# Four graph layers on one core: node tiles ordered by group count, last node stage moved into the last edge loop

## The chip, the cores and the metric

The kernel runs on one core of a Trainium2 chip. The metric is the device time of one execution in microseconds (us). The core has five engines that run beside each other, each with its own in-order queue: TensorE (PE, with its weight loads PEld), VectorE (DVE), ScalarE (ACT), GpSimd (POOL) and SyncE (SP), which here only issues transfers. Engines wait for each other through semaphores.

## What is computed

2048 nodes with 512 features, 32768 edges sorted by destination, all float32. Four layers follow each other, each added to its input and normalised over the features:

```python
x = LN(x + segment_sum(edge_weight * (x @ W0.T)[dst], src))                  # layer 0
m = segment_sum(relu(x[src] + edge_attr_64 @ W_e + b_e), dst)                # layer 1
x = LN(x + silu(BN(silu(BN(((1+eps)*x + m) @ W1 + b1)) @ W2 + b2)))
x = LN(x + tensor_product_layer(x, edge_attr_4, edge_attr_8, src, dst))      # layer 2
h = x @ W_self.T + (segment_sum(x[src], dst) / max(deg, 1)) @ W_neigh.T + bias
x = LN(x + (LN(h) * gamma + beta))                                           # layer 3
```

BN normalises over the nodes, LN over the features.

## The kernel before

**Tiles.** Nodes lie in NT = 16 tiles of 128. Edges are binned by the tile of their destination, and each bin is padded to groups of 256 edges, that is NG = 144 groups, two edge tiles of 128 each (ST = 288 edge tiles). A loop turn handles U = 16 edge tiles: 18 turns. Layer 0 uses groups of one tile, binned by source: 272 tiles in 17 turns.

**Setting up.** `bins` on DVE (called once for the destinations, then once for the sources) counts edges per bin, ranks each edge in its bin and packs the bin of every group into `bin_d` or `bin_s`. After the first call POOL scatters the edge rows to their slots in memory with 256 indirect transfers (`scatter`, L482) while DVE goes on with the second call. POOL then goes straight on to the gathers of layer 0, and SP loads rows for the small network of layer 2 only after the last scatter has landed. In the background PE projects x (`nodes0`, with `counts(1)` in its middle) and then places the layer 0 edges (`place0`).

**An edge layer.** For each edge tile POOL gathers 128 node rows by an indirect transfer into one of eight buffers `gath`, DVE makes a one-hot matrix, PE multiplies the two into a bank, and DVE adds the bank of a group to the row of the accumulator that `bin_registers` names. In layer 3 (`sums(3, ...)`) DVE also adds the one-hots to `seen`, from which the degrees come; POOL may be eight tiles ahead of PE, DVE's one-hots four, and PE three groups ahead of DVE's additions.

**Node stage of layer 1.** After the dense layers, `act1` applies Silu piece by piece (64 pieces of 128x128), `back1` turns a node tile back on PE, DVE adds it to x and takes the moments; when all 16 tiles are done comes one square root for all, and then a second pass: `norm1` normalises each tile twice (for PE into `gath`, and in place), `uturn` turns it, `keep1` and `up1` copy it and multiply it, and SP stores it to `nodes_2`. After that come two leftover pieces of the small network and the edges of layer 2.

**Node stage of layer 2.** ACT copies each accumulator row (`copy2`), PE turns it (8 pieces) and multiplies (8 products), DVE adds, takes moments and normalises; SP stores `nodes_3`. Then SP loads `w3`, bias, gamma and beta, and DVE waits for these before the first one-hot of layer 3.

**Layer 3.** In turns 1 to 16 an aside (`own3`) turns x of one node tile and multiplies it by W_self (4 turns and 4 products among the 16 edge tiles), and DVE keeps the result. When all edges are done the node stage runs over the 16 tiles: `turn3`, product with W_neigh (L1381), `sum3`, moments, `normed3` on ACT, gamma on POOL (L557), `residual3`, moments, `output3` on ACT, store by SP.

The order of work on each engine is written out by hand: what an engine does next is what its program has next.

Of the kernel before, what the change touches and what calls it, by code (L numbers as in the profile page):

```python
# [17 lines left out]
F32 = mybir.dt.float32  # L18
# [6 lines left out]
P = 128  # L25
# [58 lines left out]
def half3(n, first):  # L84

    return max(1, 2 * n) if first else min(2 * n + 3, 2 * NT)
# [14 lines left out]
def build(nc, a):  # L101
    ctx = ExitStack()
    with ctx:
# [35 lines left out]
        bin_d = sb("bin_d", [P, NG // 4], I32)  # L139
        idx = sb("idx", [P, 2, H8], I32)  # L140
# [60 lines left out]
        y_in = dense0[:, 4:6, :].rearrange("p a (t c) -> p (a t) c", c=NY)  # L201
        gcmp = [acc[:, 8192:8192 + NG * NT].rearrange("p (g b) -> p g b", b=NT),
# [43 lines left out]
        dn = [sb(f"dn{k}", [P, 8, P], F32, s2d) for k in range(2)]  # L246
        dnT = [sb(f"dnT{k}", [P, 8, P], F32, s2d) for k in range(2)]
        dz = [wbuf[:, 5632 + D * k:5632 + D * (k + 1)] for k in range(2)]
        z3, t3, r3, y3 = ([gath[2 * k], gath[2 * k + 1]] for k in range(4))
        st3 = sb("st3", [P, 4, 6], F32, s2d)  # L250
        mv3 = sb("mv3", [P, 4, 2], F32, s2d)
        std3 = sb("std3", [P, 4], F32, s2d)
        sc3 = sb("sc3", [P, 4], F32, s2d)
        sh3 = sb("sh3", [P, 4], F32, s2d)
# [31 lines left out]
        w3 = wbuf[:, 0:4096].rearrange("p (k n) -> p k n", k=8)  # L286
        bias3, gamma3, beta3 = (wbuf[:, 4096 + D * k:4096 + D * (k + 1)] for k in range(3))

        own = acc[:, NT * D:2 * NT * D].rearrange("p (n d) -> p n d", d=D)
# [4 lines left out]
        def mlp_weights(load, to, name):  # L294
# [4 lines left out]
            for e in range(2):  # L299
                load(to.m2[64 * e:64 * e + 64, 64 * e:64 * e + 64], a["L2_gnn_W_mlp2"], name)  # L300
                load(to.m3[64 * e:64 * e + 64, 64 * e:64 * e + 64], a["L2_gnn_W_mlp3"], name)

# [4 lines left out]
        def _(sp):  # L307
# [101 lines left out]
            def up(i):  # L409
                for s in range(2):  # L410
                    n = i * 2 + s
                    sp.wait_ge(sem("L1_ub"), n + 1)
                    gate(sp)
                    sp.dma_start(table[1][bass.ds(n * P, P), :], gath[s][:, :]).then_inc(sem(f"L1_st{s}"), 16)

            turns(sp, NT // 2, up)
# [14 lines left out]
            sp.wait_ge(sem("mlp_st"), 64 * HALVES)  # L431
            with sp.Fori(1, TURNS - 1) as i:
                stack2(i)
            stack2(TURNS - 1)


            def nodes3(i):
                for s in range(2):
                    n = i * 2 + s
                    sp.wait_ge(sem("x_norm"), 2 * NT + n + 1)  # L440
                    gate(sp)
                    sp.dma_start(table[2][bass.ds(n * P, P), :], x_res[:, bass.ds(n, 1), :]).then_inc(sem("L2_st"), 16)

            turns(sp, NT // 2, nodes3)
            sp.wait_ge(sem("L2_mm"), NT)
            load(w3, a["w3"].rearrange("(k p) n -> p k n", p=P), "s_dense")
            for k, name in enumerate(("bias", "gamma", "beta")):
                load((bias3, gamma3, beta3)[k], a[name], "s_dense")

            for n in range(NT):  # L450
                sp.wait_ge(sem("L3_y"), n + 1)
                sp.dma_start(a["out"][n * P:n * P + P, :], y3[n % 2][:, :]).then_inc(sem(f"L3_st{n % 2}"), 16)
            for s in range(2):
                sp.wait_ge(sem(f"L3_st{s}"), 16 * (NT // 2))
# [3 lines left out]
        def _(pool):  # L458
# [89 lines left out]
            pool.wait_ge(sem("L2_hs"), 1)  # L548
# [12 lines left out]
        def _(act):  # L561
# [279 lines left out]
            def keep1(i, ss):  # L841
                at_n = ahead(i, ss, 2, NT // 2)
                if at_n is None:
                    return
# [66 lines left out]
            def copy2(i, ss):  # L911
                at_n = ahead(i, ss, 2, NT // 2)
                if at_n is None:
                    return
# [956 lines left out]
```

## Time and profile before

| | |
|---|---|
| three runs | 2712.83, 2715.50, 2715.62 us, median 2715.5 us |
| the profiled execution | 2714.32 us, span 2712.4 us, granted clock 0.96 |
| busy share of the span | PE 87%, PEld 52%, DVE 75%, ACT 48%, POOL 61% |
| instructions | 49621 |
| a gather from `nodes`, issue to landing | 3.6 us, median of 864 |

The profile's page gives the busy time of each engine; its timeline gives instructions in order of time with the idle time ahead of them and what ended it; the chain of waits goes back from the last instruction to what released each. "PEclk" is the TensorE clock granted, where 1.00 is 2.4 GHz and 0.50 is 1.2 GHz.

### The profile page before, as it was taken

What the parts mean: (1) busy time and instruction counts of PE and PEld (TensorE: products, weight loads), DVE (VectorE), ACT (ScalarE), POOL (GpSimd) and SP (SyncE); (2) the same over time, 40 slices, a digit from 0 to 9 for tenths busy, and PEclk for the clock granted to TensorE, in tenths of its full rate; (3) what the DMA queues carried; (4) which work ended last, traced back from release to release, by engine and by line L of the source; (5) the groups of instructions that cost most, each with busy time, mean ns of one, the idle gap of its engine ahead of it and who ended that gap; (6) DMA issues with size and microseconds to landing.
All of it is one profiled execution on the core that took longest, in us unless ns stands there. A gap on an engine that the chain in (4) does not pass through costs nothing.

```text
span 2712.4 us, 49621 instructions
## 1 busy us (share of the span) xinstructions
PE 2373.4 (87%) x9340; PEld 1414.7 (52%) x9340; DVE 2041.9 (75%) x5269; ACT 1299.8 (48%) x3440; POOL 1645.9 (61%) x1731
## 2 busy tenths in 40 slices
PE   1977729999939999989997899999999977999987
PEld 0466614444426666644444677777777773333333
DVE  7599928878779999962105599999999965666648
ACT  1488823333246666551325677777777650101005
POOL 4777777777757666630002577777777616777742
PEclk9999959999969999999997899999999998999999
DMA  9422248888857777760000544544445326777751
GB/s 315 117 61 60 66 151 283 287 288 289 270 168 221 217 217 218 216 116 0 0 0 29 163 146 146 153 142 145 147 147 151 113 77 214 203 204 204 204 113 63
DMA packets 222538, 428.77 MB, mean 158 GB/s; under 512 B 100368, under 2 KB 102032, under 8 KB 222352
## 3 DMA queue, kind: packets, MB, share of 16 engines
q0 software_dynamic: 99072, 308.37, 39.0%
q1 hardware_dynamic: 117184, 109.56, 12.9%
q10 hardware_dynamic: 6224, 10.20, 1.1%
q8 instruction: 21, 0.34, 0.1%
q14 instruction: 37, 0.30, 0.0%
HBM read 363.65 MB, written 62.13 MB: 157 GB/s over the span
## 4 chain that ended last, share of the span: by engine, by line
PE 39%; DVE 20%; issue 11%; DMA 7%; DVEq 4%; ACT 2%; POOL 2%; SPq 0%; POOLq 0%; ACTq 0%
PE bank L1112 8%; PE bank L1118 6%; DMA gath<-nodes,idx 5%; PE bank L1211 4%; PE bank L1198 4%; PE bank L1179 3%; DVE dot L1718 3%; DVE acc L1746 3%; DVE dot L1713 3%; PE bank L1089 2%; DVE msg L1612 2%; DVE prod L1723 2%; PE bank L1292 1%; PE bank L1153 1%; PE bank L1354 1%
## 5 line engine op out<-in xcount | busy, mean ns | idle before, releaser
L495 POOL DMA_INDIRECT gath<-nodes,idx x576 | 563.4, 978 | 232.2 <-issue 133.0
L535 POOL DMA_INDIRECT gath<-nodes,idx x288 | 294.4, 1022 | 214.2 <-PE bank L1296 83.0
L891 ACT ACTIVATE scaled<-wbuf,slot 128x128 f32<-128x128 f32 x1152 | 364.2, 387 | 0.4 <-POOL wbuf L524 0.4
L482 POOL DMA_INDIRECT slots_by_dst<-stage_d,drow x256 | 274.3, 1072 | 115.0 <-issue 74.4
L1118 PE MATMUL bank<-gath,wbuf 128*128 128x512 f32 x576 | 295.6, 619 | 51.5 <-DVE wbuf L1511 27.0
L495 POOL DMA_INDIRECT gath<-projected,idx x272 | 261.4, 961 | 85.6 <-issue 61.2
L1294 PEld LDWEIGHTS bank<-prod,scaled 128*128 128x128 f32 x1728 | 238.4, 192 | 138.8 <-issue 138.8
L1292 PE MATMUL bank<-prod,scaled 128*128 128x512 f32 x576 | 294.6, 593 | 0.0
L1112 PE MATMUL bank<-gath,small 128*128 128x512 f32 x544 | 263.4, 602 | 10.6 <-DVE small L1508 4.4
L1528 DVE TENSOR_TENSOR acc<-acc,bank 128x512 f32 x272 | 186.8, 687 | 94.4 <-PE bank L1112 80.8
L1294 PE MATMUL bank<-prod,scaled 128*128 128x128 f32 x1728 | 239.7, 275 | 0.0
L1179 PE MATMUL bank<-msg,oh 128*128 128x512 f32 x432 | 220.5, 592 | 0.5 <-ACT msg L738 0.5
L1069 PE MATMUL bank<-of_tile,of_lane 128*128 128x272 f32 x1024 | 169.3, 307 | 56.0 <-ACT of_lane L637 55.5
L1118 PEld LDWEIGHTS bank<-gath,wbuf 128*128 128x128 f32 x576 | 96.4, 190 | 220.3 <-issue 191.5
L738 ACT ACTIVATE msg<-msg 128x512 f32<-128x512 f32 x216 | 136.4, 631 | 149.3 <-DVE msg L1612 149.3
L887 ACT ACTIVATE dot<-gath,slot 128x128 f32<-128x128 f32 x288 | 115.1, 400 | 187.0 <-DVE prod L1723 186.5
L1153 PE MATMUL bank<-we_hi,rowT 128*128 128x512 f32 x288 | 195.8, 680 | 9.7 <-DVE msg L1612 8.1
L1612 DVE TENSOR_TENSOR msg<-bank,gath 128x512 f32<-128x512 f32 x288 | 196.1, 681 | 10.5 <-PE bank L1154 7.0
L524 POOL TENSOR_SCALAR wbuf<-iota,slot 128x128 f32<-128x128 f32 x288 | 181.2, 629 | 9.4 <-PE bank L1296 0.2
L1746 DVE TENSOR_TENSOR acc<-acc,bank 128x512 f32 x288 | 183.1, 674 | 3.2 <-PE bank L1296 2.8
L1069 PEld LDWEIGHTS bank<-of_tile,of_lane 128*128 128x128 f32 x1024 | 140.5, 188 | 85.5 <-DVE of_lane L1465 56.5
L1112 PEld LDWEIGHTS bank<-gath,small 128*128 128x128 f32 x544 | 96.2, 191 | 129.9 <-issue 97.1
(244 smaller groups left out, 4902.9 us busy)
## 6 DMA issues: line engine op xcount, KB each, us to landing
acc<-slots_by_dst SPq DMA_DIRECT2D x70, 320.0 KB, 4.7
last_parts<-hidden SPq DMA_DIRECT2D x36, 512.0 KB, 3.9
gath<-nodes,idx POOLq DMA_INDIRECT x864, 3.6
slots_by_dst<-pad_d SPq DMA_DIRECT2D x1, 11520.0 KB, 35.2
hidden<-last_hi SPq DMA_DIRECT2D x72, 128.0 KB
hidden<-last_lo SPq DMA_DIRECT2D x72, 128.0 KB
stage_d<-in_edge_attr SPq DMA_DIRECT2D x32, 256.0 KB
nodes<-gath SPq DMA_DIRECT2D x32, 256.0 KB, 2.0
```

What stands on the lines that cost most here:

```text
L482: pool.indirect_dma_start(slots_d, bass.IndirectOffsetOnAxis(ap=drow[:, h, k:k + 1], axis=0), stage_d[:, h, k, :], None).then_inc(sem(f"s_ ...
L495: pool.indirect_dma_start(gath[k][:, :], None, source, bass.IndirectOffsetOnAxis(ap=idx[:, h, k:k + 1], axis=0))\
L535: pool.indirect_dma_start(gath[k][:, :], None, table[1], bass.IndirectOffsetOnAxis(ap=idx[:, h, k:k + 1], axis=0))\
L891: nc.scalar.activation(scaled[j % 4][:, m, :], oh2[:, k, :], ACT.Copy, scale=y[:, m:m + 1])\
L1069: ins = nc.tensor.matmul(bank[value][:, 0:ST0], of_lane[j % 4][:, value, :], of_tile[j % 4][:, :], start=isinstance(i, int) and i == 0 and ...
L1112: nc.tensor.matmul(bank[j % 4][:, :], oh[:, k, :], gath[k][:, :], start=True, stop=True)\
L1118: nc.tensor.matmul(bank[j // 2 % 4][:, :], oh[:, k, :], gath[k][:, :], start=j % 2 == 0, stop=j % 2 == 1)\
L1179: nc.tensor.matmul(bank[4 + j // 2 % 2][:, :], oh1[:, j % H8, :], msg[j % 4][:, :], start=j % 2 == 0, stop=j % 2 == 1).then_inc(sem("L1_se ...
L1292: nc.tensor.matmul(bank[b][:, :], o[:, 0, :], q[:, 1:5, :], start=first, stop=last)
L1294: nc.tensor.matmul(bank[2 + b][:, P * m:P * m + P], o[:, 1 + m, :], q[:, 0, :], start=first and m == 0, stop=False, skip_group_check=True)
L1612: v.tensor_tensor(msg[j % 4][:, :], bank[j % 4][:, :], gath[k][:, :], ALU.add).then_inc(sem("L1_add"), 1)
L1746: ins = v.tensor_tensor(at, at, bank[2 * part + b][:, :], ALU.add)
```

## The change

Four things.

1. `bins` ranks the 16 node tiles by number of groups, smallest first, lays the groups out in that order, and keeps the tile at each rank (`rank_d`, `rank_s`). A register loaded from that table (`ranked`) names the tile wherever a stage goes by rank.
2. The node stage of layer 1 is one written-out pass. Silu works on 16 pieces of 128x512 ahead of it; the square root comes for four tiles at a time; each tile is normalised once, in place, five steps after it was summed.
3. The node stage of layer 2 no longer copies accumulator rows; `acc` is cleared once 8 tiles are turned. W_self, bias and beta are loaded at the start of the layer 2 edges; W_neigh and gamma after turn 0 of layer 3.
4. The node stage of layer 3 runs rank by rank in the edge turns 3 to 17: turn i handles rank k = i - 3, at fixed places among the 16 edge tiles. Sorted smallest first, rank k is complete after at most 9(k+1) groups, and 8(k+3) are done by then. Rank 15 comes after the last edge. Both halves of the layer (x and neighbour sum) are multiplied in the turn; gamma moves from POOL to DVE, and the first normalisation from ACT to DVE.

```diff
 # bins (DVE), called twice
-                step(v.tensor_tensor_scan(gend[:, :], grp[:, :], grp[:, :], 0.0, ALU.add, ALU.bypass))
+                step(v.scalar_tensor_tensor(size_key, grp[:, :], float(NT), iota_b, ALU.mult, ALU.add))
+                step(v.tensor_tensor(rank_le, expand(size_key, 1, NT), expand(size_key, 2, NT), ALU.is_le))
+                step(v.tensor_tensor(rank_tmp, rank_le, expand(grp[:, :], 1, NT), ALU.mult))
+                step(v.tensor_reduce(gend[:, :], rank_tmp, AX.X, ALU.add))
...
+                step(v.tensor_reduce(rank_of, rank_le, AX.X, ALU.add))
+                step(v.tensor_tensor(rank_le, expand(rank_of, 1, NT), expand(iota[:, 1:NT + 1], 2, NT), ALU.is_equal))
+                step(v.tensor_tensor(rank_tmp, rank_le, expand(iota_b, 1, NT), ALU.mult))
+                step(v.tensor_reduce(ordered, rank_tmp, AX.X, ALU.add))
+                step(v.tensor_copy(bin_at_rank[:, :], ordered))
+                step(v.tensor_tensor(rank_tmp, rank_le, expand(grp[:, :], 1, NT), ALU.mult))
+                step(v.tensor_reduce(gend[:, :], rank_tmp, AX.X, ALU.add))
+                step(v.tensor_tensor_scan(rank_end, gend[:, :], gend[:, :], 0.0, ALU.add, ALU.bypass))
...
-                step(v.tensor_tensor(gcmp[turn], expand(gend[:, :], 1, groups), expand(iota[:, 0:groups], 2, NT), ALU.is_le))
+                step(v.tensor_tensor(gcmp[turn], expand(rank_end, 1, groups), expand(iota[:, 0:groups], 2, NT), ALU.is_le))
+                step(v.tensor_tensor(gcmp[turn], gcmp[turn], expand(next_bin, 1, groups), ALU.mult))
 # node stage of layer 1, PE
+            for n in range(NT + 6):
+                if n < NT:
+                    back1(n)
+                if 5 <= n < NT + 5:
+                    uturn(n - 5)      # waits for x_norm of tile n - 5
+                if n >= 6:
+                    up1(n - 6)
 # node stage of layer 1, DVE
+            for n in range(NT):
+                dve.wait_ge(sem("L1_btr"), n + 1)
+                v.tensor_tensor(x_res[:, n, :], x_res[:, n, :], bank[n % 2][:, :], ALU.add).then_inc(sem("L1_z"), 1)
+                dve.wait_ge(sem("L1_z"), n + 1)
+                step(v.bn_stats(nst[:, n, :], x_res[:, n, :]))
+                v.bn_aggr(nmv[:, n, :], nst[:, n, :]).then_inc(sem("L1_mv"), 1)
+                if n % 4 == 0 and n > 0:
+                    inverse1(n // 4 - 1)
+                if n >= 5:
+                    normed1(n - 5)
+            inverse1(NT // 4 - 1)
+            for n in range(NT - 5, NT):
+                normed1(n)
 # layer 3, PE, called ahead of edge tile j of turn i
+            def node3(i, j):
+                k = i - 3
...
+                if j == 2:
+                    own_turn3(k)
+                if j == 3:
+                    sum_turn3(k, 4)
+                if j == 4:
+                    degree3(k)
+                if 6 <= j < 10:
+                    neighbours3(k, j - 6)
+                if j == 10:
+                    pe.wait_ge(sem("L3_rdeg"), k + 1)
+                if 10 <= j < 14:
+                    self3(k, j - 10, 0, 7)
 # layer 3, ACT, turn i
+                idx3(i, 1)
+                if started:
+                    n = ranked(mybir.EngineType.Activation, rank_d, k)
+                    own_copy3(k, n)
+                    sum_copy3(k, n)
+                    own_turned3(k, 0)
+                    turned3(k, 4)
+                if not isinstance(i, int) or i >= 4:
+                    root3(k - 1, 1)
+                    output3(k - 1)
                 idx3(i, 2)
...
+                if started:
+                    root3(k, 0)
 # layer 3, DVE, after the one-hot of place j
+                if j == 1 and before:
+                    residual3(k - 1)
+                if j == 3 and started:
+                    n = ranked(mybir.EngineType.DVE, rank_d, k)
+                    v.tensor_tensor(x3, x_flat[:, bass.ds(n * D, D)], beta3, ALU.add)
+                if j == 4 and started:
+                    degree3(k)
+                if j == 6 and before:
+                    shift3(k - 1)
+                if j == 14 and started:
+                    sum3(k, 7)
```

`sum3` is now four DVE instructions (divide by degree and add bias, add the other product, stats, aggregate), `residual3` five (reciprocal, subtract mean times gamma, scale and add x, stats, aggregate). In the last turn PE also begins rank 15 (`own_turn3`, two products); after it, in program order, DVE has `residual3(14)`, x plus beta, `shift3(14)`, `degree3(15)`, `sum3(15)`, `residual3(15)`, `shift3(15)`, and ACT has `root3(14, 1)`, `output3(14)`, and only then `sum_copy3(15)`.

## Rows read from the trace of the kernel before

**Rows 1.** Busy time by stretch: the edges of layer 3, then its tail.

```profile
2250.00:2624.30 374.30, 345.07 (x768) 129.76 (x768) 225.10 (x605) 33.65 (x100) 273.05 (x280) 0.99 0.71 196
2624.30:2712.40 88.10, 71.09 (x225) 37.37 (x224) 60.14 (x164) 41.06 (x80) 20.33 (x16) 0.87 0.13 48
```

**Rows 2.** Timeline of DVE while POOL scatters.

```profile
43.62 4.43 DVE L1403 TENSOR_TENSOR acc<-hi_f,iota 128x4096 f32<-128x4096 f32 x1
...
107.25 4.69 DVE L1439 TENSOR_TENSOR acc<-gend,iota 128x4352 f32<-128x4352 f32 x1
```

**Rows 3.** Timeline of POOL in the same stretch.

```profile
43.74 5.13 POOL L482 DMA_INDIRECT slots_by_dst<-stage_d,drow  x1 [0.30 <-issue]
...
57.84 0.95 POOL L482 DMA_INDIRECT slots_by_dst<-stage_d,drow  x1 [0.30 <-issue]
...
108.36 4.41 POOL L482 DMA_INDIRECT slots_by_dst<-stage_d,drow  x1 [0.30 <-issue]
```

**Rows 4.** Timeline of PE, node stage of layer 1.

```profile
1466.94 1.11 PE L1223 MATMUL bank<-ident,gath 128*128 128x128 f32 x4 [0.35 <-ACT gath L832]
...
1482.07 0.85 PE L1237 MATMUL bank<-ident,gath 128*128 128x128 f32 x3
1482.71 1.71 PE L1252 MATMUL bank<-wup,gath 128*128 128x128 f32 x8
...
1484.71 1.06 PE L1252 MATMUL bank<-wup,gath 128*128 128x128 f32 x8
```

**Rows 5.** PE's busy time and granted clock in two windows there.

```profile
1464.00:1468.00 4.00, 3.15 (x12) 0.50 0.00 0
...
1480.00:1484.00 4.00, 4.00 (x21) 0.50 0.10 36
```

**Rows 6.** Timeline of DVE there.

```profile
1472.72 0.68 DVE L1675 TENSOR_TENSOR x_res<-x_res,bank 128x512 f32<-128x512 f32 x1
1473.43 0.69 DVE L1677 BATCH_NORM_STATS2 nst<-x_res 128x6 f32<-128x512 f32 x1
...
1478.11 0.55 DVE L1695 TENSOR_SCALAR x_res<-x_res,nmv,nstd 128x512 f32<-128x512 f32 x1
```

**Rows 7.** Timeline of ACT: Silu of 128x512, then the node stage of layer 1.

```profile
1330.69 11.38 ACT L808 ACTIVATE acc<-acc,bshift,bscale 128x512 f32<-128x512 f32 x16
...
1448.31 24.73 ACT L832 ACTIVATE gath<-hT,bshift,bscale 128x128 f32<-128x128 f32 x64
1473.06 1.28 ACT L839 ACT_TABLE_LOAD   x1
...
1504.93 0.60 ACT L859 ACTIVATE gath<-bank 128x512 f32<-128x512 f32 x1 [0.93 <-DMA nodes<-gath]
```

**Rows 8.** The chain of waits between layers 2 and 3.

```profile
2234.36 15.19 DMA wbuf<-in_beta
```

**Rows 9.** Gathers of layer 3 on POOL, grouped by line.

```profile
L495 POOL DMA_INDIRECT gath<-nodes,idx x288 | 280.7, 975 | 108.5 <-issue 55.2 <-PE bank L1118 41.7 <-DMA nodes<-x_res 11.6
```

**Rows 10.** Timeline of PE: edges of layer 3, then its tail.

```profile
2255.81 10.38 PE L1118 MATMUL bank<-gath,wbuf 128*128 128x512 f32 x23
...
2626.57 6.10 PE L1373 MATMUL bank<-ones_r,seen 128*128 128x2 f32 x32
...
2638.65 0.60 PE L1364 MATMUL bank<-ident,acc 128*128 128x128 f32 x4
2639.08 3.60 PE L1381 MATMUL bank<-wbuf,dnT 128*128 128x512 f32 x8
```

**Rows 11.** Timeline of DVE: start of an edge turn, then the tail.

```profile
2433.11 0.48 DVE L1511 TENSOR_SCALAR wbuf<-iota,slot 128x128 f32<-128x128 f32 x2 [0.87 <-issue]
...
2638.96 0.75 DVE L1810 SCALAR_TENSOR_TENSOR gath<-bank,rdeg,acc 128x512 f32<-128x512 f32 x1 [5.71 <-PE bank L1381]
```

**Rows 12.** The last two instructions of ACT.

```profile
2707.59 0.29 ACT L983 ACTIVATE std<-mv,eps_ln 128x1 f32<-128x1 f32 x1 [2.34 <-DVE mv L1804]
2708.32 0.81 ACT L997 ACTIVATE gath<-gath,sh,sc 128x512 f32<-128x512 f32 x1 [0.43 <-DVE sh L1827]
```

More of the change, by code:

```diff
@@ L434, in _ @@
             stack2(TURNS - 1)
[L437 to L448, printed above, removed]
-            for n in range(NT):
[L451 to L454, printed above, removed]
+            for n in range(NT):
+                sp.wait_ge(sem("x_norm"), 2 * NT + n + 1)
+                sp.dma_start(table[2][n * P:n * P + P, :], x_res[:, n, :]).then_inc(sem("L2_st"), 16)
+            sp.wait_ge(sem("L3_seg"), U)
+            load(w_neigh, a["w3"].rearrange("(k p) n -> p k n", p=P)[:, 4:8, :], "s_dense")
+            load(gamma3, a["gamma"], "s_dense")
+            with sp.Fori(0, NT) as k:
+                n = ranked(mybir.EngineType.SP, rank_d, k)
+                sp.wait_ge(sem("L3_y"), k + 1)
+                sp.dma_start(a["out"][bass.ds(n * P, P), :], y3).then_inc(sem("L3_st"), 16)
+            sp.wait_ge(sem("L3_st"), 16 * NT)
         @block.gpsimd
@@ L852, in up1 @@
[L852 to L861 removed]
+                nc.scalar.activation(gath[6 + n % 2][:, :], bank[2 + n % 2][:, :], ACT.Copy).then_inc(sem("L1_uT"), 1)
@@ new lines, in up1 @@
+            def up1(n):
+                act.wait_ge(sem("L1_umm"), n + 1)
+                wait(act, sem(f"L1_st{n % 2}"), n // 2 * 16)
+                nc.scalar.activation(gath[n % 2][:, :], bank[4 + n % 2][:, :], ACT.Copy, scale=P ** -0.5).then_inc(sem("L1_ub"), 1)
+            for piece in range(16):
+                silu2(piece)
+            for n in range(4, NT + 6):
+                if n % 4 == 0 and n <= NT:
+                    root1(n // 4 - 1)
+                if 5 <= n < NT + 5:
+                    keep1(n - 5)
+                if n >= 6:
+                    up1(n - 6)
@@ L1012, in _ @@
+            turns(act, TURNS, edges3, first=FIRST3)
+            root3(NT - 2, 1)
+            output3(NT - 2)
+            sum_copy3(NT - 1, ranked(mybir.EngineType.Activation, rank_d, NT - 1))
+            turned3(NT - 1, 6)
+            root3(NT - 1, 0)
+            root3(NT - 1, 1)
             output3(NT - 1)
@@ L1239, in uturn, with up1 @@
                 ins.then_inc(sem("L1_utr"), 1)
+            def up1(n):
+                s = n % 2
+                pe.wait_ge(sem("L1_uT"), n + 1)
+                wait(pe, sem("L1_ub"), n - 1)
+                for m in range(4):
+                    ins = nc.tensor.matmul(bank[4 + s][:, P * m:P * m + P], gath[6 + s][:, P * m:P * m + P],
+                                           wup[:, min(m, 1), :], start=True, stop=True)
+                ins.then_inc(sem("L1_umm"), 1)
             pe.wait_ge(sem("s_wup"), 32)
```

512 lines of the change are left out of this document (219 added, 293 removed).

## The prediction, made before the changed kernel was run

> **What bounds the kernel now.** I read the page first, then busy time by stretch, the chain of waits, and the timelines of the stages that the diff touches. In the rows by stretch the numbers after the length are the busy time of PE, PEld, DVE, ACT and POOL, then the granted clock.
>
> The edges of layer 3 last 374.3 us for 288 edge tiles, 1.30 us each [rows 1]. POOL's gathers take 0.975 us and some 0.28 us passes between two (280.7 busy, and issue time besides the waits) [rows 9], so POOL alone asks for 1.25 us per tile, 360 us in all. PE is busy for 345 us of the same stretch, DVE for 225, ACT for 34 [rows 1]. The tail after the last edge is 88.1 us, with every engine waiting for another. Between layer 2 and layer 3 the chain is one transfer of 15.2 us, beta behind the weights [rows 8]. While POOL scatters, its queue is the chain, and its transfers stand still when DVE runs a long instruction: one takes 5.13 us where DVE's L1403 takes 4.43, another 4.41 where L1439 takes 4.69 [rows 2, 3]; undisturbed ones take 0.95. The node stage of layer 1 runs from 1448.3 to 1505.5, that is 57.2 us from the first Silu to the last copy of ACT [rows 7].
>
> **Setting up: +8 us.** DVE gets two kinds of new work: about a dozen instructions of 16x16 elements in each call (estimated at 0.45 us each: 1.1 ns an element as in L1439 [rows 2], and some 0.15 for the instruction) and a second pass over the group table, 2304 elements in the first call (4.69 x 2304/4352 = 2.5 us) and 4352 in the second (4.7 us). Three of the small ones stand ahead of the rows for the scatter: it starts 1.3 us later. DVE itself has cover: in the first call it then waits for PE's counts, and placing ends long before the scatter does. But the multiplications read two tensors in SBUF, as the two instructions that stopped POOL did [rows 2, 3]. In the first call the pass falls on POOL's first transfers and pushes the later long ones after them: 3.5 us with the late start. In the second call L1439's twin stops POOL for 4.41 - 0.95 = 3.5 us or up to its whole 4.7; I take 4.0. Small ones together 0.5. All of it passes on, since POOL gathers for layer 0 right after the scatter. Bounds: 1.3 (nothing stands still) and 11 (each pass counts in full).
>
> The Trainium skill (SBUF — State Buffer, Who interferes with whom) says that tensor_tensor with both inputs in SBUF contends with GpSimd's reads, but infers that it leaves descriptor generation alone. By that inference the second call would cost nothing and setting up 1.3 us. The trace differs: L1439 is such an instruction.
>
> **Node stage of layer 1: +29 us.** The written-out pass saves ACT work (16 Silus of 0.71 us, against 24.7 us [rows 7]) and DVE's second normalisation. But look at the order on PE: back1(n), uturn(n-5), up1(n-6), and then back1(n+1). uturn(n-5) waits for normed1(n-5), which DVE issues at the end of its step n; and DVE's step n+1 waits for back1(n+1), queued behind uturn(n-5) and up1(n-6). So from step 5 on PE and DVE alternate. DVE's step: 0.71 + 0.73 + 0.10 + 0.55 = 2.1 us [rows 6]. PE's: 0.15 to start, 0.85 for uturn, 1.55 for up1, 1.11 for back1 = 3.65 us at half clock [rows 4]; at full clock 0.15 + 0.45 + 0.9 + 0.6 = 2.1. Which clock? In this stage PE is granted 0.50 while busy for 3.15 of 4.00 us, and still while busy for all of 4.00 [rows 5]; in the new loop it would work for 3.5 of 5.8 us, less than that, so half clock. Then: Silu pieces from 1448.3, first back at 1451.1, steps 0 to 4 of 1.55 us end at 1460.1; the first square root comes after 16 Silus and a table load (1448.3 + 11.4 + 1.3 + 0.5 = 1461.5); step 5 ends at 1463.8, step 6 (without up1) at 1468.0, steps 7 to 15 take 9 x 5.8 = 52.2 and two reciprocals 0.4: 1520.6. Then the last four tiles: up1(9), a copy, square root and reciprocal ahead of the next normalisation 4.7; five pairs of uturn and up1, the first 4 us of them at half clock, 8.3; the last copy 0.6: 1534.2, against 1505.5. Bounds: +13 at full clock, +33 if the pairs too stay at half. What follows (two pieces of the small network) is unchanged and starts that much later.
>
> **Node stage of layer 2 and the start of layer 3: -11.6 us.** ACT's first copy goes (estimated at 1.1 us, twice the 0.60 of a copy half its size [rows 7], less its fixed part); after it PE's turns and products and DVE's step stay as they are, and PE has no idle time between them now, so the rest of the copies was hidden. DVE no longer waits for the weights, but PE now waits for the first gather, which is now issued as the transfer of beta starts, at 2234.4, and lands under its cover [rows 8]: 1.1 earlier for the copy, with 1.3 to issue and 3.8 to land (3.6 is the median in the table above), PE starts at 2238.4 where it had 2250.0.
>
> **Edges of layer 3: +53 us.** A turn of 16 tiles costs POOL 20.0 us [rows 9]. PE needs 0.89 us per tile when it doesn't wait (10.38 us for 23 halves [rows 10]), 14.2 a turn; the aside added 0.44 + 3.44 before (issue to issue in [rows 10]), and now is 2 x (0.44 + 3.44) + 0.38 for the degree (6.10 / 16): 22.3 us. So from turn 3 PE, not POOL, is the slower. And the asides wait. DVE's sum3 at place 14 takes some 2.6 us (0.75 + 0.7 + 0.7 + 0.2 and the gaps [rows 6, 11]); root3 on ACT stands at the end of its turn and waits for it; behind root3 are, on ACT, idx3, a register load and own_copy3; and PE's own_turn3 at place 2 waits for that. Counted from the end of tile 13: DVE 0.9 (its two additions for tile 13, estimated from 0.68 for 512 elements [rows 6]) + 0.25 + 2.6 = 3.7; ACT 0.35 for the root [rows 12], 0.3 for the indices, 0.5 to 0.9 for the register (DVE's two take 0.87 with the rest of a loop turn [rows 11]), 0.6 to copy: 5.6; PE is there after four tiles, 3.5. It stands still for 2.2 us in each turn: 24.5. DVE: 225.1 / 18 = 12.5 us a turn [rows 1] - 1.4 + some 7.3 new + 0.9 for its register = 19.3, so it has slack. Sum: three turns at 20.0, one at 22.5, 13 at 24.5, the last 26.7 with the start of rank 15: 60 + 22.5 + 318.5 + 26.7 = 427.7 against 374.3. Bounds: no wait at all 22.3 a turn (-29), a DVE that comes late in each turn 26 (+20). The transfers that move in (W_neigh and gamma, 1.25 MB on SP) fall in turn 1, two turns ahead of their use.
>
> **Tail: -58.6 us.** After the last tile: residual3(14) 2.7, x plus beta 1.2, shift 0.4, output3(14) 0.8, register 0.5 and copy 0.6 on ACT, turn and copy 1.4, products 1.7 + 3.4 behind it (twice that if PE has fallen to half clock in 7 idle us, as I expect: +5.5), sum3 2.6, root, residual3, root, shift 4.0, output 0.8 [rows 12], then 3.3 to the end as now (2709.1 to 2712.4): with the last addition 0.9, 29.5 against 88.1 [rows 1].
>
> **Sum.** 8 + 29 - 11.6 + 53.4 - 58.6 = +20.2 us on the profiled execution's 2714.3 us, which is 1.2 below the median shown: 2735.7. I predict 2735 us.
>
> **Rivals.** (a) As summed, 2735, own range 2717 to 2753: chance 0.43. (b) The other sign: ACT gets its copy out before PE comes to place 2, so PE never stands in layer 3: 13 x 2.2 = 28.6 less, 2706. It decides when root3 plus register and copy end within 3.5 us of tile 13; against it stands sum3, which by itself ends at 3.7. For it: ACT is nearly idle, and DVE may be earlier than I count. 0.20. (c) TensorE gets full clock in the layer 1 loop: 9 x 1.55 + 2.5 = 16.5 less, 2718. Speaks for it: in the present stage the clock did rise in the end; against it: it rose behind the window in which PE had no gap at all, and the new loop has a gap in each step [rows 5]. 0.10. (d) DVE bounds layer 3: if its asides cost 26 us a turn with late one-hots (PE can be only four tiles past them), 13 x 1.5 = 20 more, 2755. 0.17. (e) Setting up costs 1.3 only, or the tail keeps full clock: 2728. 0.10. That the sort does nothing for order is excluded: rank k always needs no more than 9(k+1) groups.
>
> **Numbers.** About 0.2% (5 us) is what a measurement can tell from no change: 2710 to 2721. Slower: nearly all of (a), (d), (e), 0.66; same: (c) and edges of (a), 0.13; faster: (b), 0.21. The range 2700 to 2759 reaches to (b) and to (d).
>
> **What would show it.** Right: the scatter's last transfer starts some 8 us later, with transfers of over 4 us beside L1439's successor; back1, DVE's step and uturn alternate in steps of 5.8 us at 0.50; the last copy of that stage 29 us later relative to its first Silu; no transfer between layers 2 and 3 in the chain; own_turn3 waits some 2 us for ACT in each turn; turns of 24.5 us; 30 us from the last edge to the end. Wrong: steps of 4.3 us, turns of 22.3 or 26 us, or a scatter that starts and ends as before.

## The result, and the profile after

The changed kernel takes 2741.3 us (median of four runs, 2736.9 to 2745.9), the kernel before beside it 2715.6 us (2712.8 to 2717.2). The ratio is 1.0097, 95% interval 1.0082 to 1.0112: the change makes it slower by 26 us. The prediction said 2735 us, 2700 to 2759.

The profiled execution took 2741.0 us, 26.7 more than that of before. The marks of the two traces, in us, split this up by the prediction's steps:

| stage, from mark to mark | before | after | difference | predicted |
|---|---|---|---|---|
| start to the first gather of layer 0 | 396.1 | 412.1 | +16.0 | +8 |
| from there to the first Silu of the node stage of layer 1 | 1052.2 | 1051.2 | -1.1 | 0 |
| node stage of layer 1, first Silu to last copy | 57.2 | 82.5 | +25.3 | +29 |
| small network and edges of layer 2 | 670.3 | 666.9 | -3.4 | 0 |
| last addition of layer 2 to PE's first tile of layer 3 | 74.2 | 59.9 | -14.3 | -11.6 |
| edges of layer 3 | 374.3 | 441.1 | +66.7 | +53.4 |
| tail | 88.1 | 25.6 | -62.5 | -58.6 |
| sum | | | +26.7 | +20.2 |

**Setting up.** The timeline of the changed kernel at the first scatter (start, length, engine or queue, line; SPq and ACTq are the queues on which SP and ACT issue transfers):

```profile
38.13 0.49 ACTq L581 DMA_DIRECT2D x_res<-in_x  x1
...
38.75 1.20 SPq L347 DMA_DIRECT2D drow<-row  x1
...
41.40 6.19 SPq L344 DMA_DIRECT2D stage_d<-acc  x1
...
47.64 6.11 SPq L347 DMA_DIRECT2D drow<-row  x1
...
52.18 4.40 POOL L491 DMA_INDIRECT slots_by_dst<-stage_d,drow  x1 [45.80 <-DMA drow<-row]
56.88 8.19 POOL L491 DMA_INDIRECT slots_by_dst<-stage_d,drow  x1 [0.30 <-issue]
...
109.84 4.69 DVE L1441 TENSOR_TENSOR acc<-acc,iota 128x4352 f32<-128x4352 f32 x1
109.92 5.45 POOL L491 DMA_INDIRECT slots_by_dst<-stage_d,drow  x1 [0.30 <-issue]
114.57 4.69 DVE L1442 TENSOR_TENSOR acc<-acc 128x4352 f32<-128x4352 f32 x1
115.67 4.42 POOL L491 DMA_INDIRECT slots_by_dst<-stage_d,drow  x1 [0.30 <-issue]
119.29 4.69 DVE L1443 TENSOR_REDUCE gsum<-acc 128x272 f32<-128x4352 f32 x1
120.40 0.97 POOL L491 DMA_INDIRECT slots_by_dst<-stage_d,drow  x1 [0.30 <-issue]
```

Two things cost time here. The new pass L1442 holds one of POOL's transfers for 4.42 us, as its twin did before [rows 3]. And the first scatter starts at 52.18, where it was 40.95: SP issues its staging transfers 1.3 us later than before, and now ACT's load of all of x (38.13) comes ahead of the indices (`drow`, 38.75) that the first scatter waits for.

**Node stage of layer 1.** Two steps of the new loop on PE, DVE and ACT:

```profile
1486.39 0.69 DVE L1684 TENSOR_TENSOR x_res<-x_res,bank 128x512 f32<-128x512 f32 x1 [3.77 <-PE bank L1203]
...
1487.94 0.52 DVE L1679 TENSOR_SCALAR x_res<-x_res,nmv,nstd 128x512 f32<-128x512 f32 x1
1488.51 0.48 PE L1210 MATMUL bank<-ident,x_res 128*128 128x128 f32 x1 [2.16 <-DVE x_res L1679]
1488.78 0.85 PE L1212 MATMUL bank<-ident,x_res 128*128 128x128 f32 x3
1489.41 1.91 PE L1221 MATMUL bank<-wup,gath 128*128 128x128 f32 x8
...
1491.12 1.06 PE L1203 MATMUL bank<-ident,hT 128*128 128x128 f32 x4
...
1492.22 0.69 DVE L1684 TENSOR_TENSOR x_res<-x_res,bank 128x512 f32<-128x512 f32 x1 [3.77 <-PE bank L1203]
...
1494.42 0.48 PE L1210 MATMUL bank<-ident,x_res 128*128 128x128 f32 x1 [2.24 <-DVE x_res L1679]
```

PE waits 2.16 us for the normalisation (L1679), DVE waits 3.77 us for back1 (L1203), one after the other, 5.8 us a step. PE's instructions have the lengths of half clock in [rows 4]. Busy time of the engines by stretch (PE, PEld, DVE, ACT, POOL, then the granted clock, the share of DMA and GB/s):

```profile
1463.26:1482.00 18.74, 8.26 (x32) 6.00 (x32) 10.80 (x22) 13.57 (x19) 10.74 (x1) 0.51 0.12 32
1482.00:1500.00 18.00, 10.86 (x48) 9.82 (x48) 6.65 (x15) 3.77 (x7) 0.00 (x0) 0.57 0.12 45
1500.00:1520.00 20.00, 12.92 (x64) 11.49 (x64) 6.50 (x15) 4.96 (x9) 0.00 (x0) 0.61 0.10 39
1520.00:1545.80 25.80, 17.28 (x113) 16.07 (x113) 8.03 (x18) 9.91 (x19) 0.00 (x0) 0.77 0.24 89
```

**Layer 3.** The same view for its middle and end; the first two stretches are two turns that follow each other:

```profile
2489.12:2513.78 24.66, 21.93 (x59) 10.06 (x59) 17.16 (x46) 4.77 (x13) 15.85 (x17) 1.00 0.65 182
2513.78:2540.12 26.34, 23.60 (x59) 10.86 (x59) 17.18 (x46) 4.85 (x13) 15.71 (x17) 0.94 0.59 169
...
2713.60:2739.20 25.60, 8.98 (x19) 4.31 (x18) 9.79 (x24) 4.23 (x9) 0.00 (x0) 0.68 0.05 20
```

These answer to [rows 1]. In the first turn PE works for 21.93 of 24.66 us. The second has the same 59 instructions and takes 1.68 us more, with a granted clock of 0.94 instead of 1.00. From the start of rank 0's turn to that of rank 14's there are 14 turns in 353.8 us, 25.27 on average: five are of 26.3 to 26.4 us, and one of 25.5 with a wait of only 2.0. The waits of PE over the layer, and the end of a turn in the timeline:

```profile
PE bank L1309 <- ACT own_row L942: 36.9, 14, 2.7
PE bank L1100 <- DMA gath<-nodes,idx: 19.3, 10, 11.4
```

```profile
2509.13 0.75 DVE L1796 SCALAR_TENSOR_TENSOR acc<-bank,deg,wbuf 128x512 f32<-128x512 f32 x1
...
2511.48 0.18 DVE L1788 BATCH_NORM_AGGREGATE mv<-st 128x2 f32<-128x6 f32 x1 [0.15 <-DVE st L1785]
...
2511.70 0.29 ACT L937 ACTIVATE std<-mv,eps_ln 128x1 f32<-128x1 f32 x1 [12.55 <-DVE mv L1788]
...
2512.18 0.31 ACT L930 ACTIVATE slot<-small 128x128 f32 x1 [0.19 <-issue]
2512.40 0.20 ACT L931 ACTIVATE idx<-small 128x8 int32 x1
2513.02 0.63 ACT L942 ACTIVATE own_row<-x_res 128x512 f32 x1 [0.42 <-issue]
...
2513.78 0.65 PE L1309 MATMUL bank<-ident,own_row 128*128 128x128 f32 x4 [2.73 <-ACT own_row L942]
2514.26 1.38 PE L1100 MATMUL bank<-gath,wbuf 128*128 128x512 f32 x2
2515.43 1.06 PE L1316 MATMUL bank<-ident,sum_row 128*128 128x128 f32 x4
```

Read it downwards: sum3 on DVE, root3, the indices, a register (0.42 us of issue) and the copy on ACT, then own_turn3 on PE, which stood still for 2.73 us. Behind it two edge multiplications take 1.38 us, where they take 1.02 at the same place of the turn before.

### The profile page after: what moved, and what is told of

Its sections match the earlier page's. It is cut to its first block, busy times and chain, and to the rows that moved or that the text cites. A ratio compares the mean times of both kernels' runs of the same rounds, so it can differ in the third digit from the quotient of the medians.

```text
span 2739.2 us, 49389 instructions
## 1 busy us (share of the span) xinstructions
PE 2359.4 (86%) x9340; PEld 1432.2 (52%) x9340; DVE 2064.3 (75%) x5314; ACT 1276.1 (47%) x3396; POOL 1631.4 (60%) x1715
## 4 chain that ended last, share of the span: by engine, by line
PE 58%; DVE 12%; issue 6%; DMA 4%; DVEq 2%; ACT 2%; POOL 1%; SPq 0%; ACTq 0%; POOLq 0%
PE bank L1094 8%; PE bank L1100 7%; PE bank L1269 7%; PE bank L1271 5%; PE bank L1193 4%; PE bank L1180 4%; PE bank L1161 4%; DMA gath<-nodes,idx 2%; PE bank L1337 2%; PE bank L1253 2%; PE bank L1330 2%; PE bank L1071 2%; PE bank L1254 2%; DVE msg L1615 2%; PE bank L1273 2%
## 5 line engine op out<-in xcount | busy, mean ns | idle before, releaser
L1100 PEld LDWEIGHTS bank<-gath,wbuf 128*128 128x128 f32 x576 | 106.4, 196 | 151.7 <-issue 115.4
L1540 DVE TENSOR_TENSOR seen<-seen,wbuf 128x256 f32 x144 | 61.4, 426 | 137.2 <-PE bank L1100 128.3
```

What stands on the lines that cost most here:

```text
L1100: nc.tensor.matmul(bank[j // 2 % 4][:, :], oh[:, k, :], gath[k][:, :], start=j % 2 == 0, stop=j % 2 == 1)\
```

## The experiments

Ratios are to the kernel before, run on the same chip, with their 95% intervals. The last column is the ratio's distance to that of the changed kernel, (ratio - 1.0097) x 2715 us; taken from two intervals of about 4 us each way, it is good to some 6 us. Where less than that matters, the trace decides. The seventh kernel is built on the kernel before, all others on the changed one.

| run | edit | ratio | to the changed kernel |
|---|---|---|---|
| order | layer 1: uturn and up1 one step later | 0.9979 [0.9970, 0.9989] | -32 us |
| fill layer 1 | useless work in PE's wait there | 1.0048 [1.0033, 1.0064] | -13 |
| copy | layer 3: copy ahead of root3 | 1.0051 [1.0034, 1.0068] | -12 |
| late sum | sum3 at place 15 | 1.0129 [1.0112, 1.0146] | +9 |
| filled | 3.44 us of useless work in PE's wait in layer 3 | 1.0113 [1.0096, 1.0129] | +4 |
| half filled | 1.72 us of it | 1.0070 [1.0055, 1.0086] | -7 |
| sort alone | kernel before with the sort only | 1.0052 [1.0035, 1.0070] | |
| x late | loads of ACT behind the staging | 1.0082 [1.0066, 1.0099] | -4 |
| no second sort | source tiles unsorted | 1.0095 [1.0076, 1.0115] | -1 |
| next turn | layer 3 spread over the next turn | 0.9936 [0.9920, 0.9953] | -44 |
| all | order, next turn, x late, no second sort | 0.9784 [0.9771, 0.9798] | -85 |

### Layer 1: the order on PE

```diff
-            for n in range(NT + 6):
+            for n in range(NT + 7):
                 if n < NT:
                     back1(n)
-                if 5 <= n < NT + 5:
-                    uturn(n - 5)
-                if n >= 6:
-                    up1(n - 6)
+                if 6 <= n < NT + 6:
+                    uturn(n - 6)
+                if n >= 7:
+                    up1(n - 7)
```

ACT's copies behind the two move by one step as well.

> The changed kernel with one edit: in the node stage of layer 1, PE's uturn and up1 (and ACT's copies of them) stand one step later, uturn(n-6) and up1(n-7), so that uturn no longer waits for the normalisation that DVE does at the end of the very step whose back1 it holds up. Theory (PE and DVE alternate): the wait of about 2.2 us of PE for DVE and of 3.8 us of DVE for PE in each of some ten steps goes, PE then works through back1, uturn and up1 without a gap, 3.5 us a step at half clock or 2.0 at full. From step 6 on ten steps of 5.5 become 2.2 to 3.5: the stage falls from 82.5 us to 50 to 62, the kernel by 20 to 33 us to 2708 to 2721. Rival (ACT's copies or the clock set the pace, not the order): the stage stays within 5 us of 82.5 and the kernel at 2736 to 2741.

Measured: 2707.0 us, faster than the kernel before. The stage, from the first Silu to the end of the last copy, takes 48.1 us (1463.3 to 1511.4) instead of 82.5. One step of it in this kernel's timeline:

```profile
1489.47 0.68 DVE L1684 TENSOR_TENSOR x_res<-x_res,bank 128x512 f32<-128x512 f32 x1
...
1490.89 0.47 PEld L1203 LDWEIGHTS bank<-ident,hT 128*128 128x128 f32 x4
...
1491.01 0.60 PE L1203 MATMUL bank<-ident,hT 128*128 128x128 f32 x4
1491.01 0.52 DVE L1679 TENSOR_SCALAR x_res<-x_res,nmv,nstd 128x512 f32<-128x512 f32 x1
...
1491.58 0.33 PE L1210 MATMUL bank<-ident,x_res 128*128 128x128 f32 x1
1491.64 0.69 DVE L1684 TENSOR_TENSOR x_res<-x_res,bank 128x512 f32<-128x512 f32 x1
```

DVE's additions (L1684) now follow each other at 2.2 us, PE and DVE work beside each other, and PE has the lengths of full clock. That holds from 1485 on (granted clock 1.00); before it the clock is 0.57 to 0.65 here too. Time and stage lie just under what was expected. Nothing but the order was changed, so the alternation of PE and DVE is shown to be the cause of the longer stage. How much of it was waiting and how much clock, the next run separates.

### Layer 1: the wait filled

```diff
+                if 5 <= n < NT:
+                    for q in range(2):
+                        nc.tensor.matmul(bank[7][:, :], ident[:, :], hT[:, q, 0:512], start=True, stop=True)
                 if 5 <= n < NT + 5:
                     uturn(n - 5)
```

> The changed kernel with useless work in the node stage of layer 1: in steps 5 to 15, ahead of uturn, PE multiplies two times 512 columns (four instructions, 1.72 us at full clock, 3.44 at half) into a bank that nothing uses, within its wait of 2.16 us for DVE. Theory (the pause in each step is what keeps the granted clock low, so that without it PE gets full clock): the steps fall from 5.0 to 5.8 us to 4.2 to 4.4, with 2.1 us of PE and 2.1 of DVE in turn, the stage from 82.5 to 68 to 72 us, the kernel 2727 to 2731. Rival (the clock stays at 0.50 in this stage whatever PE does): the useless work takes 3.44 us where the wait was 2.16, each step 1.3 us more: 2750 to 2755.

Measured: 2724.8 us, 13 us less than the changed kernel by the ratios, although PE does more. The stage takes 70.8 us. Two stretches of it:

```profile
1482.00:1500.00 18.00, 16.17 (x88) 10.47 (x87) 8.76 (x19) 5.56 (x10) 0.00 (x0) 1.00 0.16 59
1500.00:1520.00 20.00, 17.38 (x95) 11.14 (x93) 9.36 (x20) 5.87 (x11) 0.00 (x0) 1.00 0.18 66
```

The steps are 4.16 us (L1210 at 1493.07, 1497.23, 1501.39), the granted clock is 1.00 where it was 0.57 and 0.61, and PE's wait for DVE in a step is 0.44 us where it was 2.16. So the clock was low because of the pause in each step, and it cost 12 of the 34 us that the order cost (82.5 - 70.8, of 82.5 - 48.1); the rest was the waiting itself.

### Layer 3: what PE waits for

```diff
                 if started:
                     n = ranked(mybir.EngineType.Activation, rank_d, k)
-                    own_copy3(k, n)
+                    if isinstance(i, int) and i == 3:
+                        own_copy3(k, n)
                     sum_copy3(k, n)
...
                 idx3(i, 2)
+                if started:
+                    own_copy3(k + 1, ranked(mybir.EngineType.Activation, rank_d, k + 1))
...
                 if started:
                     root3(k, 0)
```

> The changed kernel with one edit: in layer 3 ACT makes the copy for own_turn3 of the next rank before it waits in root3, not behind it. Theory (PE's wait of 2.6 us at place 2 hangs on sum3, root3 and the copy in a row): own_turn3 waits no more, a turn is PE's own work of 22.0 to 22.4 us against 24.66, 13 turns give 29 to 34 us, the kernel 2707 to 2712. Rival 1 (the wait moves on by one place to sum_turn3, whose copy still stands behind root3): the turn loses 1 us at most, 2728 or more. Rival 2 (POOL's gathers are what PE really waits for): PE waits for gath tiles instead, the turn stays above 24.

Measured: 2726.3 us. The time lies between the theory and the first rival, and what happens is the first rival. own_turn3 waits no more, as the theory had it, but the turn falls to 24.19 us only, because the wait moves on:

```profile
PE bank L1318 <- ACT sum_row L947: 8.9, 6, 1.5
PE bank L1102 <- DVE wbuf L1516: 3.0, 6, 0.5
```

(the waits of PE in 150 us of this kernel, in which it has six turns). The copy of the neighbour sums needs DVE's addition for the last tile, and that stands behind sum3 on DVE:

```profile
2504.36 0.68 DVE L1543 TENSOR_TENSOR acc<-acc,bank 128x512 f32 x1
...
2505.11 0.63 ACT L947 ACTIVATE sum_row<-acc 128x512 f32 x1 [0.54 <-DVE acc L1543]
...
2505.79 0.66 PE L1318 MATMUL bank<-ident,sum_row 128*128 128x128 f32 x4 [1.48 <-ACT sum_row L947]
```

All turns from the second on are 23.6 to 24.2 us; none is a slow one. Moving one link of the chain is not enough; sum3 itself holds the next aside up too.

The opposite edit, sum3 one place later:

```diff
-                if j == 14 and started:
+                if j == 15 and started:
                     sum3(k, 7)
```

> The changed kernel with one edit: DVE's sum3 stands at place 15 of the turn instead of 14, one edge tile later. Theory (the turn is closed by the chain sum3, root3, ACT's copy, own_turn3): each of the 13 turns becomes longer by the time of one tile on PE, 0.9 to 1.2 us, 12 to 16 us in all: 2753 to 2757. Rival (PE waits for something else at place 2, or sum3's place has slack): no change, 2741 within 3.

Measured: 2747.1 us. The direction is the theory's, the size half of it. The wait grows from 2.73 to 2.97 us only: at place 15 DVE has one more one-hot to make before sum3, but it does not wait for another tile, since it adds a group only behind the aside. Eight of the 14 turns are now slow ones (26.0 to 26.6 us) where six were, which is half of the 6.5 us that the 14 turns have grown by.

### Layer 3: the slow turns

```diff
                 if j == 2:
+                    wait(pe, sem("L3_xT"), k)
+                    for q in range(4):
+                        nc.tensor.matmul(bank[6][:, :], ident[:, :], w_self[:, q, :], start=True, stop=True)
                     own_turn3(k)
```

> The changed kernel with useless work added: at place 2 of each turn of layer 3 PE multiplies four times 512 columns (1.7 us at full clock) into the bank that own_turn3 overwrites, within its wait of 2.7 us for ACT's copy. Theory (turns of 26.3 us are turns of 24.66 in which the granted clock is 0.50 for some us behind the wait; with about 1 us of wait left the clock stays up): all turns 24.66 us, six or seven times 1.67 us less, 10 to 12 us: 2729 to 2731, although PE does more. Rival 1 (the fall of the clock has nothing to do with the wait): 26.3 us turns remain, 2741. Rival 2 (added work costs time): over 2743.

Measured: 2740.7 us. All 14 turns take 25.13 or 25.14 us, none is slow. But each multiplication takes two instructions of 0.43 us, so the added work is 3.44 us and reaches past the wait of 2.73: the turn is 0.5 us longer than a quick one, and what the clock gives back (10 us) is mostly lost again (14 x 0.5 = 7). The expected 2729 to 2731 us was missed: the expectation had counted half the work. By time alone this run is inconclusive, so it was repeated with two multiplications instead of four:

> As the run with useless work at place 2 of layer 3, but half as much of it: two multiplications, of which that run showed each to take two instructions of 0.43 us, so 1.72 us in the wait of 2.73. Theory (a wait left uncovered costs PE's clock in every second turn; that run had no slow turn but its 3.44 us of useless work reached past the wait and lengthened all turns to 25.13): now every turn is 24.66 us, 14 turns 9 to 11 us less than those of the changed kernel: 2730 to 2732. Rival (a remaining gap of 1 us is still enough to lose the clock in some turns): turns of 26.3 remain and the kernel stays at 2736 to 2741.

Measured: 2728.7 us, and all turns 24.6 us or less. The two turns that answer to those of the changed kernel, and the wait that is left:

```profile
2481.30:2505.80 24.50, 23.61 (x62) 10.78 (x62) 17.16 (x46) 4.62 (x13) 15.75 (x17) 1.00 0.65 181
2505.80:2530.40 24.60, 23.64 (x62) 10.80 (x62) 17.15 (x46) 4.71 (x13) 15.84 (x17) 1.00 0.67 182
```

```profile
2505.85 0.66 PE L1309 MATMUL bank<-ident,own_row 128*128 128x128 f32 x4 [0.93 <-ACT own_row L942]
```

The 14 turns take 342.8 us against 353.8. The theory holds: the wait of 2.73 us costs itself, and in six turns of 14 another 1.67 us of clock behind it.

### Layer 3: the chain taken out of the turn's end

```diff
                 if j == 1 and before:
-                    residual3(k - 1)
+                    sum3(k - 1, 7)
...
-                if j == 6 and before:
+                if j == 7 and before:
+                    residual3(k - 1)
+                if j == 10 and before:
                     shift3(k - 1)
-                if j == 14 and started:
+                if j == 14 and isinstance(i, int) and i == TURNS - 1:
                     sum3(k, 7)
```

On PE sum_turn3 and degree3 move to places 4 and 5, on DVE degree3 to 5 and x plus beta to 12; on ACT root3(k - 1, 0) comes after turned3(k), then the copy for the next rank.

> The changed kernel with the work of a rank in layer 3 spread over two turns: sum3 of rank k-1 at place 1 of the next turn (after DVE's last addition), residual3 at 7, shift3 at 10, x plus beta at 12; sum_turn3 and the degree one place later (4 and 5); ACT copies the next rank's row in the middle of a turn. Only the last turn keeps its sum3 at place 14. Theory (the wait of 2.7 us and, behind it in about every second turn, some 3.7 us at half clock that cost another 1.67, are all that stands between the turn and PE's own 21.9 us): turns of 22.0 to 22.6 us against 25.3 on average, 14 turns give 38 to 46 us, the kernel 2695 to 2703. Rival (a wait stays, now on sum_row or on one-hots, as in the run with the copy moved: 24.2 us a turn): 2722 to 2728.

Measured: 2692.2 us, faster than the kernel before, and 3 us under the expected range. PE does not wait once in the middle of the layer, and a turn is its own work:

```profile
2508.70:2530.40 21.70, 21.70 (x59) 10.08 (x58) 17.07 (x46) 5.00 (x13) 15.82 (x16) 1.00 0.73 205
```

14 turns in 304.7 us against 353.8: 49 us. The waits were 36.9 us of that, the clock of the six slow turns 10; the rest, some 2 us, is PE's own work, 21.70 a turn instead of 21.93. PE is then what bounds the layer: POOL has 15.8 us of transfers in the 21.7.

### Setting up

The sort alone, put into the kernel before:

> The kernel before with one part of the change alone: the tiles of nodes are sorted (both calls of bins as in the changed kernel); layers 1 to 3 are as before. Theory (the setting up costs 16 us, of which 11 lie ahead of the first scatter, because the staging transfers fall behind ACT's load of x): 14 to 17 us above the kernel before, ratio 1.005 to 1.006, and the first gather of layer 0 at 410 to 413 us. Rival (the other parts of the change have a hand in the late start, or layer 0 takes the delay back): 5 us or less, ratio under 1.002.

Measured: 2725.1 us, ratio 1.0052, that is 14 us; the first scatter starts at 47.97, the first gather of layer 0 at 407.5, 11.4 us later than before. The time is as expected, the gather 2.5 us earlier than that. So the sort alone costs this, and the time shows no later stage that gives it back, though the interval (9 to 19 us) would hide a few us.

The start is not the same from kernel to kernel, though nine of them carry the same setting up. In the timelines it goes with how far the first indices (`drow`) are issued ahead of x or behind it:

| kernels | indices, against x | indices to first scatter | first gather |
|---|---|---|---|
| before | 0.98 us ahead | 3.5 us | 396.1 |
| sort alone | 0.14 ahead | 9.2 | 407.5 |
| order, copy, late sum, half filled, fill layer 1, next turn | 0.16 to 0.49 behind | 8.4 to 10.0 | 408.4 to 409.5 |
| changed kernel, filled | 0.62 and 0.75 behind | 13.4, 13.3 | 412.1, 412.6 |

Being first is not enough: with 0.14 us of lead the first scatter is about as late as with x just ahead, and only the kernel before, with 0.98 us, has 3.5. Each row rests on one profiled execution of a kernel; whether executions of one kernel differ in the same way is not shown. The profile of the changed kernel shows the dearest of these cases. Holding x, and the loads that ACT issues behind it, back makes the test:

```diff
+            act.wait_ge(sem("s_stage_d1"), 48)
             load(x_res[:, :, :], a["x"].rearrange("(n p) d -> p n d", p=P), "s_x")
```

> The changed kernel with one edit: ACT's queue issues its loads of x, w0 and the rest only when the first two staging blocks have landed (a wait on the second block's three transfers). Theory (what delays the first scatter is that the staging transfers stand behind the 4 MB of x): first scatter near 41 us as before plus the 1.3 us of the sort, at 42 to 43 instead of 52.2; the first gather of layer 0 about 8 to 10 us earlier than 412.1, the kernel 2731 to 2734. x then lands some 6 us later, which placing has room for. Rival (the scatter's own 4 to 8 us transfers come later, when x runs beside them, and take the gain back): first scatter early, but the first gather within 3 us of 412 and the kernel at 2739 to 2742.

Measured: 2731.9 us, 4 us less than the changed kernel by the ratios. The same transfers in this kernel's timeline:

```profile
38.76 0.68 SPq L347 DMA_DIRECT2D drow<-row  x1
...
40.80 0.98 SPq L347 DMA_DIRECT2D drow<-row  x1
42.35 2.20 POOL L491 DMA_INDIRECT slots_by_dst<-stage_d,drow  x1 [35.97 <-DMA drow<-row]
43.50 0.47 ACTq L581 DMA_DIRECT2D x_res<-in_x  x1
```

The first scatter starts 3.6 us after its indices are issued, where it was 13.4, and the first gather of layer 0 stands at 403.8: 7.8 us after that of before, close to the +8 that was predicted. Now the first scatters do stand beside the new pass of the first call, and the first two take 2.20 and 2.12 us where they took 1.17 and 1.01. The start is 9.8 us earlier than in the changed kernel, the gather 8.3. Against the middle case of the table it is 4.5 to 5.7 us; the ratio's 4 us, good to some 6, agrees with either. Between the two queues the Trainium skill (DMA: Bandwidth & Descriptors, Queues, rings and completion order) says that each DMA engine takes packets in turn from every queue with work for it; with x in flight the small staging transfers share with it, and this trace agrees, 13.4 us against 3.6.

The second call of `bins` without the sort (its ranking of the tiles goes too):

```diff
+                if turn == 1:
+                    step(v.tensor_tensor(gcmp[turn], expand(gend[:, :], 1, groups), expand(iota[:, 0:groups], 2, NT), ALU.is_le))
+                    step(v.tensor_reduce(of_group, gcmp[turn], AX.X, ALU.add))
+                    ...
+                    return
```

> The changed kernel with one edit: the second call of bins (source tiles for layer 0, whose order nothing uses) sorts nothing; it goes back to the scan, one comparison and one sum, so that the multiplication of 4352 elements and ten small instructions are gone from it. Theory (the multiplication with two inputs in SBUF holds POOL's transfer up for 4.42 us, where an undisturbed one takes 0.97): first gather of layer 0 3.5 to 5 us earlier than 412.1, the kernel 2736 to 2738. Rival (POOL is not held up by it, or makes it good): within 1 us.

Measured: 2737.8 us, ratio 1.0095, which by time can't be told from the changed kernel. The trace can: the first scatter starts at 48.09 and the first gather at 405.04, 356.95 us later, where it is 359.5 to 361.3 in the seven kernels of the two middle rows of the table. So the second sort costs 2.6 to 4.4 us, near the 3.45 by which L1442 lengthens one transfer (4.42 - 0.97). The run below with all edits, against the one with x late, gives 3.7 (357.8 against 361.5 us from first scatter to first gather).

### All together

> The changed kernel with four edits together: the order in layer 1's node stage (34 us less alone), layer 3 spread over the next turn (49 less alone, of which some 4 came from an earlier first scatter), ACT's loads behind the staging blocks (8 us earlier first gather) and no sort in the second call of bins (3.5 to 4 us). If the parts add up, the profiled first gather of layer 0 stands at 399 to 401 us and the kernel at 2741 - 34 - 45 - 9 - 4 = 2649, ratio to the kernel before 0.976 to 0.980. If they get in each other's way (an earlier layer waits for a later one's gathers), 2655 to 2670.

Measured: 2652.0 us, ratio 0.9784: 2.2% faster than the kernel before. The first gather of layer 0 stands at 400.3, the node stage of layer 1 takes 47.4 us, all but the first of the 14 turns of layer 3 21.7. The parts add up within their intervals: 32 + 44 + 4 + 1 = 81 us by the single ratios, 85 together.

## Why the prediction was right, and where it was off

It had the sign, and the time lies in its range, 6 us above the number; the two costly stages are costly by the mechanism that it gave. Two terms were too small by 8 and 13 us, four others came out cheaper by 3 to 4 us each and one by 1. That 21 us of one sign met 15 of the other is luck; the steps are not as close as the sum.

**Setting up, +8 predicted, +16.0 measured.** The step that failed is "it starts 1.3 us later". The 1.3 us is right for SP's issue (37.56 against 36.22), but it lets ACT's load of x go first, and the scatter starts 7 us later in most kernels and 11 in this one. With x held back the stage costs 7.8. The measured +16.0 lies outside the term's own bounds of 1.3 and 11. The stall in the first call did not come in this kernel, as the scatter had not begun when the new pass ran; with x held back it did. The one in the second call came; the runs give 2.6 to 4.4 us of it against the 4.0 taken. By the Trainium skill's inference (SBUF — State Buffer, Who interferes with whom) it would cost nothing. L1442, a tensor_tensor with both inputs in SBUF, has a transfer of 4.42 us beside it, so the measurement decides against the inference; for tensor_reduce the page says that it never contends, and there the trace agrees: L1443 is as long, and the transfer beside it takes 0.97.

**Node stage of layer 1, +29 predicted, +25.3 measured.** The alternation, its cause and its steps are as written: 5.84 and 5.91 us for steps at half clock against 5.8. But not all steps stayed there: the nine from 1482.7 on take 49.7 us, 5.5 on average, where the prediction has 52.2, since the clock was at full level for parts of some (0.57 to 0.61 by stretch). Rival (c), full clock throughout, is what the filled wait brought about, 4.16 us a step against its 4.3. The Trainium skill (TensorE: Matmul & The Clock Gate, A second HAM failure mode: psum-queue depth-cycling) tells of a kernel whose engine idles so often between groups of matmuls that its clock swings between the two levels; the steps here of 5.0 to 5.9 us with the same instructions agree.

**The small network behind it, unchanged predicted, -3.4 us.** In both kernels PE's first eight instructions behind the stage take 1.13 us, that is full clock. Before, the clock fell right behind them, and a pair of the next multiplications took 2.08 us; now the pair (L1071) takes 1.13. What keeps the clock up is not shown: in the run with the wait filled the pairs take 1.98 to 2.07 us again, and in the one with all edits the second half of them does.

**Layer 2 and the start of layer 3, -11.6 predicted, -14.3 measured.** No transfer of weights is left in the chain there, as described. From the last addition of layer 2 to the first gather of layer 3 it is 56.3 us where it was 58.8, so 2.5 earlier and not 1.1; PE follows the gather by 3.6 us where it was 15.4.

**Edges of layer 3, +53.4 predicted, +66.7 measured.** The wait stands where it was put, for the reason given: 2.73 us against 2.2, a turn of 24.66 against 24.5. The term that was mis-sized is the price of that wait. 13 turns at 24.5 and one at 22.5 make 341 us, 14 x 22.3 of work and 28.6 of waits; the trace has 353.8, of which 14 x 21.93 = 307.0 are work, 36.9 waits, and 10 the six slow turns. So the work was 5.2 too dear, the waits 8.3 too cheap, and the 10 not in the sum at all. The prediction thought of half clock for the tail and for layer 1, not here, and so put that cost at nothing without a reason. The first three turns took 2.7 us more than their sum, the last 2.2 less. Rival (b) did not come about, as sum3 alone ended later than PE was there, and (d) neither: DVE is busy for 17.2 of 24.7 us.

**Tail, -58.6 predicted, -62.5 measured.** PE stood for 6.8 us as expected and fell to half clock, but only the first four of twelve multiplications ran at it throughout: some 3 us instead of 5.5. The terms of the prediction's tail add up to 29.8 us, not 29.5.

Left open: which turns of layer 3 become slow, six of 14 in the changed kernel, eight in another with nearly the same wait, and five in the run with layer 1's order changed, where the wait is the same. The runs show what takes the slow turns away, not what picks them.

## What to carry to other kernels

When a loop is written out by hand, follow one item round it: a step that waits for another engine must not stand in the queue ahead of what that engine needs for its next step, and one place of delay for the waiting step can turn alternation back into overlap. Put the chain of small steps that ends a stage where the next turn doesn't need its engine, and look at all asides behind it, since freeing one can move the wait to the next. Look at the granted clock behind a wait of TensorE that returns in each turn, which can cost more than its length (2.73 us cost another 1.67 in six turns of 14 here, a wait of 1.5 with one of 0.5 nothing), and price an earlier or later issue by what other queue it lets go first.

## What the runs showed of the hardware

- The same useless multiplications made the kernel faster: 1.72 us of them in a wait of 2.73 took away six slow turns of 1.67 us each; in layer 1 they shortened steps of 5.5 us to 4.16, with the granted clock at 1.00 instead of some 0.6. No turn with a wait of 0.94 us, or with waits of 1.5 and 0.5, lost clock in these runs.
- A transfer with an indirect address on POOL takes 4.4 us when DVE runs a tensor_tensor of 4.69 us with both inputs in SBUF, and 0.97 beside a tensor_reduce of the same length.
- A small transfer released its reader 13.4 us after its issue when a load of 4 MB had been issued on another queue 0.6 us before it, 9.2 us after it when it was 0.14 us ahead of the load, and 3.5 us when it was 1.0 us ahead. Some 1.6 us of order were worth 10 us.
